# First attention, first batch: products that nothing reads in TensorE's waits ahead of and between the first scores

## The diff under test

A product of 128 rows by 128 columns of weights with 512 moving columns, from the rounded `wq` into the bank `M_`, is put in 28 times: 10 ahead of the first scores, 7 behind them, 7 behind the second half's, and 4 behind the scores of batch 1's first half. No other instruction reads what they write.

```diff
+                def unread(n):
+
+                    high = keep["wq"][0]
+                    for _ in range(n):
+                        nc.tensor.matmul(M_[:, :], high[:, 0, 0:128], high.rearrange("p c n -> p (c n)"), start=True, stop=True)
+
                 for j in range(AHEAD):
                     piece(j)
+                unread(10)
                 scores(0, 0)
+                unread(7)
 
                 for j in range(AHEAD - 4, AHEAD):
                     wait_emptied(pe, j)
                 pe.wait_ge(blank, 1)
                 turn_minus(0, 0)
                 scores(0, 1)
+                unread(7)
 
                 pe.wait_ge(zeroed, 1)
                 pe.wait_ge(select_here, 2 * 16)
...
                     if ahead:
                         scores(t + 1, 0)
+                    if t == 0:
+                        unread(4)
                     between(t, 0, piece)
                     between(t, 1, piece)
```

## The computation

```python
x = x + tanh(g_xattn[0]) * L0_xattn(layernorm(x), ctx, ctx, Wq, bq, Wk, bk, Wv, bv, Wo, bo, mask, causal=1)
x = x + tanh(g_ffn[0])   * L0_ffn(layernorm(x), w_gate, w_up, w_down)      # quantised, maxima over the whole tensor
x = x + tanh(g_xattn[1]) * L1_xattn(layernorm(x), ctx, wq, wk, wv, wo, rel_bias)
x = x + tanh(g_ffn[1])   * L1_ffn(layernorm(x), weight)

# L0_xattn: 16 heads of 16 columns, T = 100 queries
q, k, v = q @ Wq.T + bq, k @ Wk.T + bk, v @ Wv.T + bv
alphas  = softmax(where(causal and mask, q k^T / 4, -inf))
out     = (alphas @ v) @ Wo.T + bo
```

## Baseline

| | us |
|---|---|
| median of 3 runs | 652.47 |
| lowest and highest | 650.27, 656.35 |
| profiled execution, its time | 651.19 |
| its span on the slowest core (core 7) | 649.2 |
| TensorE busy in the span | 492.7 (76%) |
| VectorE busy | 467.5 (72%) |
| ScalarE busy | 424.0 (65%) |

### One profiled run, no edit

One profiled execution on the slowest core, in us unless ns is written; L12 is line 12 of the kernel. 1 busy time (PEld: TensorE's weight loads), 2 busy tenths in 40 slices (PEclk: granted clock), 3 DMA queues, 4 the chain that ended last, 5 costly groups with the idle time before them and its releaser, 6 DMA issues. The chain is left out here.

```text
span 649.2 us, 13458 instructions; the slowest of 8 cores (642.6 to 649.2 us)
## 1 busy us (share of the span) xinstructions
PE 492.7 (76%) x4835; PEld 420.0 (65%) x4835; DVE 467.5 (72%) x1095; ACT 424.0 (65%) x747; POOL 172.9 (27%) x225
## 2 busy tenths in 40 slices
PE   3749998889999999898964999978810017688884
PEld 3646887778888888776743999967610017356662
DVE  4634798988787877666645675499998975587972
ACT  4335778777878787865631654599996965177561
POOL 2213236677677767213220000000000002060000
PEclk9876999999999999999995999999965559658997
DMA  6896777867675857603534100010041024666000
GB/s 152 184 206 160 167 171 183 192 158 171 139 171 127 179 109 168 138 15 89 128 78 138 56 1 0 1 41 2 0 115 57 0 41 80 125 122 138 8 8 13
DMA packets 47979, 65.42 MB, mean 101 GB/s; under 512 B 15366, under 2 KB 44395, under 8 KB 45963
## 3 DMA queue, kind: packets, MB, share of 16 engines
q1 hardware_dynamic: 46427, 63.28, 43.8%
q10 hardware_dynamic: 1488, 1.29, 0.7%
HBM read 46.57 MB, written 17.95 MB: 99 GB/s over the span
## 5 line engine op out<-in xcount | busy, mean ns | idle before, releaser
L913 DVE TENSOR_REDUCE b_S<-b_S 100x8 f32<-100x800 f32 x64 | 63.7, 995 | 25.2 <-PE b_S L542 25.1
L732 ACT CAST b_qs<-b_ST 16x400 bf16<-16x400 f32 x128 | 56.0, 484 | 35.2 <-PE b_ST L569 34.3
L741 ACT ACTIVATE b_p<-b_ST 100x400 f32<-100x400 f32 x128 | 57.4, 501 | 10.8 <-PE b_ST L542 9.9
L73 PE MATMUL c_P<-up,late 128*128 128x400 f32 x288 | 56.5, 349 | 9.6 <-ACT up L1193 9.6
L73 PEld LDWEIGHTS c_P<-up,late 128*128 128x128 f32 x288 | 51.3, 188 | 14.5 <-ACT up L1193 10.4
L1894 POOL TENSOR_TENSOR h_rstd<-h_ve,neg_half 100x1 f32<-100x1 f32 x4 | 2.6, 642 | 203.9 <-DVE h_ve L109 203.9
L73 PE MATMUL c_P<-up,w_gate_high 128*128 128x400 f32 x192 | 52.2, 353 | 4.4 <-DVE up L1274 4.4
L1067 POOL TENSOR_TENSOR b_rstd<-b_ve,neg_half 100x1 f32<-100x1 f32 x32 | 17.8, 557 | 115.4 <-DVE b_ve L974 115.4
L542 PEld LDWEIGHTS b_S<-b_ks,b_qs 96*100 96x100 bf16 x512 | 43.7, 130 | 6.4
L542 PEld LDWEIGHTS b_ST<-b_qs,b_ks 112*100 112x100 bf16 x512 | 43.0, 128 | 6.2
L542 PE MATMUL b_S<-b_ks,b_qs 96*100 96x100 bf16 x512 | 45.9, 213 | 0.0
(11 more groups left out here) (326 smaller groups left out, 1589.6 us busy)
## 6 DMA issues: line engine op xcount, KB each, us to landing
b_qs<-scratch_q SPq DMA_DIRECT2D x16, 400.0 KB, 7.8
scratch_k<-b_kp SPq DMA_DIRECT2D x8, 600.0 KB, 5.6
b_ks<-scratch_k SPq DMA_DIRECT2D x8, 600.0 KB, 6.9
scratch_q<-b_qp SPq DMA_DIRECT2D x7, 600.0 KB, 3.6
b_ks<-scratch_k SPq DMA_DIRECT2D x8, 400.0 KB, 8.3
b_qs<-scratch_q SPq DMA_DIRECT2D x16, 200.0 KB, 5.1
scratch_xn1T<-xnT SPq DMA_DIRECT2D x28, 100.0 KB
up<-scratch_xn1T SPq DMA_DIRECT2D x7, 400.0 KB, 7.8
```

The source lines that it names most:

```text
L73: last = nc.tensor.matmul(out, left[a](c), right[b](c), start=(n == 0), stop=(n == len(terms) - 1))
L732: nc.scalar.copy(qs[t // G % 2][STACK:ROWS, HALF * h + 4 * b:HALF * h + 4 * b + 4, t % G * T:(t % G + 1) * T], ST[(4 * t + 2 * h) % len(ST ...
L741: nc.scalar.activation(p[r][:, :, :].rearrange("p j n -> p (j n)"), ST[n % len(ST)][0:T, 0:4 * T], ACT.Exp).then_inc(p_ready, 1)
L913: dve.tensor_reduce(top.rearrange("p (a j) -> p a j", a=2), SC[:, :, 0:4 * T].rearrange("p a (j n) -> p a j n", n=T), AX_X, ALU.max)\
```

## Measured

Run time stayed within half a per cent, up by 0.42%.

The change made the kernel slower. The median of 12 runs is 653.08 us, against 650.80 us for 12 runs of the kernel before. The ratio is 1.0042, with a 95% interval of 1.0027 to 1.0057.

A forecast was written before the change was run, and what follows sets the result against it. The gates' load, awaited by ScalarE and VectorE, was taken to absorb the 2.5 us won; only a higher clock afterwards could come through, 1.7 us gained on average, giving 650.7 us, with 646.5 to 654.5 as the range.

The forecast's parts named there:

- less 1.7 us: Average gain forecast for the kernel: about one chance in two of shortening 60 to 67 us, nothing otherwise.
- the fill keeps the clock up from 43 to 54 us: First scores' waits: 28 unread products hold TensorE's clock at 1.00 instead of 0.50; products end near 51 us, not 53.5.
- the gain ends in the wait for the gates' load: Ahead of 54.35 us: TensorE's 2.5 us won only become waiting, as ScalarE stands until 53.19 us for the gates.
- The wait of some 3 us: TensorE's wait ahead of 54.35 us for the second half's maxima, into which the 2.5 us won turn.
- the low clock from 60 to 67 us was there to be won back: TensorE busy at clock 0.50 there: 7.00 us would become about 3.5, about one chance in two.
- a longer wait ahead of the third quarter would make the clock fall early and rise by 60 us: Clock low from 54.35 us, up again before 60 us, since the products between are then nearly unbroken.
- this way to the slower side: New wait keeps clock low from 54.35 to 67 us, other cores at half clock: 2 to 3 us slower, 655 us.

## Review

### Why the prediction was wrong

The prediction was 650.7 us, with nothing or a small gain as the likely outcomes. The kernel became slower by 0.42%. The figure was counted from 652.47 us, the median of only three runs, less 1.7 us; over 12 runs the kernel before took 650.80 us. That 650.7 lies near the measured 653.08 us says nothing for the working: a gain was forecast, and a loss came.

**That the fill keeps the clock up from 43 to 54 us: right on five cores of eight.** Cores 1, 3, 4, 5 and 6 had 1.00 from 41.5 us at the latest until 53.7 us or later. On cores 0, 2 and 7 TensorE's wait ahead of the first scores was longer than the ten unread products put there, which end after 2.45 us; on core 0 3.37 us of it stayed open, and the clock fell for a short time at 46 to 50 us.

**That the gain ends in the wait for the gates' load: right.** ScalarE prepares the gates ahead of placing the maxima that TensorE needs for the first batch's third quarter of scores. With the change ScalarE of the slowest core still stood until 53.90 us for the gates, and TensorE waited 1.09 us for it, and 1.64 us on core 4. The wait of some 3 us that was forecast there was smaller and in two parts, 1.55 to 1.86 us together on the five cores. Cores without a later fall gained at most 0.7 us between the first and the last score product of the first attention. With those loads issued earlier the unread products were worth 1.2 us of that stretch (271.1 against 272.3 us) and nothing in the kernel's time (650.41 against 650.23 us); the load of the context was the next to hold the chain.

**That the low clock from 60 to 67 us was there to be won back: wrong, and this is the step that failed.** The profile page before is that of the slowest core. I took its low clock as the kernel's usual state and reckoned 3.5 us for it with one chance in two, but the other seven had the clock up again by 59.4 us and kept it until 330 us. In 58 runs of the kernel before, only 9% of the core spans are over 648.5 us. There was almost nothing to win on most cores, and a state to be fallen into on all of them. Even in the profiled execution the slowest core's span could have come down only from 649.2 us to the 647.4 us of the next core.

**That a longer wait ahead of the third quarter would make the clock fall early and rise by 60 us: wrong in its direction.** Before, TensorE was late because it ran at half clock, so that slow products filled the time until the gates had landed; cores 0 to 6 before had at most 1.2 us of waiting between 53 and 60 us, and the clock rose there. The change brings TensorE there early and at full clock. In place of the waits ahead of and between the first scores, which are now filled, new ones come at 50 to 59 us: 0.74, 1.09 and 0.88 us on core 1, 0.20, 1.64 and 0.88 us on core 4, 0.56 and 1.30 us on core 5. The clock then fell at 58.1, 58.6 and 53.7 us and stayed at 0.50 for 10.2 us. This late fall, on more cores than before, is the main cause of the measured outcome. It cost such a core about 4.5 us (276.0 to 277.2 us from the first to the last score product, against 272.4 us on the cores without it). The share of core spans over 648.5 us rose from 9% to 47%, and with eight cores one of them is then nearly always late. Over all runs of the change the cores with a mean clock of 0.895 or less had spans of 649.5 us, the others 645.0 us. With unread products in the two waits behind as well, the share over 648.5 us was 6% and the kernel took 650.01 us, as before the change. With only the wait for the gates filled it took 651.09 us (13%), with only the wait for VectorE behind it 652.53 us (21%). Some of these long spans have another cause: with the wait for the gates filled two of the traced cores took 276.2 and 275.7 us from the first to the last score product without any late fall, with scores that waited in later batches.

The prediction did name this way to the slower side, a clock low until 67 us and 2 to 3 us lost, and the medians differ by 2.3 us. But it gave this way no chance of its own and reckoned its average without it. That the size is near is in part luck: it was reckoned for one core, and a core that falls loses about 4.5 us. Where the slowest of eight sets the time, a loss of 4.5 us that meets each core about every second time outweighs a gain of 0.7 us at most on all of them.

The Trainium skill, "TensorE: Matmul & The Clock Gate", section "A second HAM failure mode: psum-queue depth-cycling" (HAM is its name for what sets this clock), says that many short idles between groups of products can make the clock swing between its two levels. The traces agree: the falls at 53.7, 58.1 and 58.6 us came with or behind the second or third of such waits, none of which was longer than 1.64 us. The Trainium skill has in the same page's section "Seeing it yourself" a caution that the traces' clock events are not always to be trusted; here the durations bear them out, with a product of the same shape taking 0.34 us at 52.88 us and 0.54 us at 58.26 us on core 1, across the fall.

### What to carry to other kernels

In this kernel filling waits with unread products kept the clock up, but it didn't shorten the chain where a load ends last; it moved the wait to the next such place, and the clock fell there instead. So fill up to the point where the real work is dense again, or not at all; here the full fill only came back to the time before. And before a low clock on the page is taken as something to win, look at the other cores: the page shows the slowest, which may be the exception.

### What the runs showed of the hardware

- The same waits don't always bring a fall. With the change core 3 waited 0.45, 1.21 and 0.88 us and core 6 0.16, 1.39 and 0.89 us, and neither fell; their spans were 641.9 and 642.8 us. On core 4 0.20, 1.64 and 0.88 us did. So these waits alone don't tell which core falls. What decides it wasn't found, and so shares of cores had to be counted.
- Once down (at 56.8 us on core 7 before, at 53.7, 58.1 and 58.6 us on cores 5, 1 and 4 after), the clock stayed down for 10.2 us on all four. Yet TensorE is shown busy for the whole 7.00 us from 60 to 67 us on cores 7, 1 and 4, and for the whole 10.20 us on core 5. With the later wait behind batch 1's second scores filled, two falls at 53.3 and 54.0 us lasted 6.8 and 3.4 us.
- A higher mean clock is no gain by itself: 0.894 as the mean of all cores and runs with the change against 0.889 before, with a mean core span that was 1.9 us longer.
